# A graph network layer pair on eight cores: beta added to the adjacency tiles by an accumulating DMA, and a new order of the quads

**Profiler page.** How to read it: one execution, slowest core, us unless ns; L and a number is a source line. 1 busy time by engine, 2 the same in 40 slices (tenths; PEclk the granted TensorE clock), 3 DMA queues, 4 the chain that set the end, 5 groups by cost and what they waited for, 6 DMA issues and landing times.

```text
span 305.7 us, 3868 instructions; the slowest of 8 cores (301.8 to 305.7 us)
## 1 busy us (share of the span) xinstructions
PE 288.3 (94%) x1183; PEld 199.2 (65%) x1183; DVE 259.2 (85%) x375; ACT 189.6 (62%) x293; POOL 228.9 (75%) x149
## 2 busy tenths in 40 slices
PE   7689799979999999999999999999999999999991
PEld 7343355646877658766887668765887678866541
DVE  3478977999999995999999997999899989994734
ACT  4555614566576646867499736784597746943740
POOL 3466893999995667978889969979899969950302
PEclk9999799999999999999999999999999999999997
DMA  6999999998689879999799969999899989940001
GB/s 130 328 369 279 343 330 341 317 339 280 225 271 284 272 185 244 193 366 301 184 323 289 346 219 226 285 369 323 250 176 357 340 270 233 311 202 0 0 0 34
DMA packets 18165, 77.46 MB, mean 253 GB/s; under 512 B 2145, under 2 KB 2401, under 8 KB 14946
## 3 DMA queue, kind: packets, MB, share of 16 engines
q1 hardware_dynamic: 16560, 71.97, 74.9%
q10 hardware_dynamic: 1586, 5.26, 7.3%
HBM read 76.96 MB, written 0.26 MB: 253 GB/s over the span
## 4 chain that ended last, share of the span: by engine, by line
PE 60%; DMA 21%; DVE 6%; POOL 4%; ACT 3%; SPq 3%; issue 2%; POOLq 0%; DVEq 0%; ACTq 0%
DMA adj<-in_adj_t 21%; PE agg_ps L450 10%; PE agg_ps L437 9%; PE agg_ps L433 9%; PE agg_ps L434 9%; PE gate_agg_ps L541 8%; POOL tile_lo L1094 3%; DVE deg_ps L889 2%; PE scr L496 2%; PE scr L484 2%; PE logit_ps L433 2%; PE logit_ps L437 2%; PE logit_ps L434 2%; PE agg_ps L468 1%; SPq L390 1%
## 5 line engine op out<-in xcount | busy, mean ns | idle before, releaser
L1094 POOL TENSOR_TENSOR tile_lo<-adj,tile_hi 128x1024 fp32r<-128x1024 f32 x69 | 179.2, 2621 | 30.4 <-ACT tile_hi L678 30.4
L889 DVE TENSOR_TENSOR deg_ps<-deg_ps,adj 128x1024 f32<-128x1024 f32 x112 | 137.4, 1227 | 10.0 <-DMA adj<-in_adj_t 3.0
L678 ACT ACTIVATE tile_hi<-adj 128x1024 fp32r<-128x1024 f32 x89 | 92.8, 1055 | 39.9 <-DMA adj<-in_adj_t 20.5
L433 PE MATMUL agg_ps<-tile_hi,h_hi 128*128 128x512 f32 x178 | 74.9, 421 | 0.0
L450 PE MATMUL agg_ps<-adj,msg 128*128 128x512 f32 x148 | 68.6, 604 | 5.2 <-DMA adj<-in_adj_t 5.2
L437 PE MATMUL agg_ps<-tile_lo,h_hi 128*128 128x512 f32 x178 | 70.0, 393 | 1.6 <-DVE tile_lo L903 1.6
L434 PE MATMUL agg_ps<-tile_hi,h_lo 128*128 128x512 f32 x178 | 69.4, 390 | 0.0
L450 PEld LDWEIGHTS agg_ps<-adj,msg 128*128 128x128 f32 x148 | 27.8, 194 | 36.3 <-issue 28.4
L903 DVE TENSOR_TENSOR tile_lo<-adj,tile_hi 128x1024 fp32r<-128x1024 f32 x20 | 39.3, 1966 | 0.8 <-ACT tile_hi L678 0.8
L437 PEld LDWEIGHTS agg_ps<-tile_lo,h_hi 128*128 128x128 f32 x178 | 33.4, 188 | 10.1 <-DVE tile_lo L903 2.1
L434 PEld LDWEIGHTS agg_ps<-tile_hi,h_lo 128*128 128x128 f32 x178 | 33.5, 188 | 8.6 <-issue 2.4
(11 more groups left out here) (127 smaller groups left out, 340.4 us busy)
## 6 DMA issues: line engine op xcount, KB each, us to landing
adj<-in_adj_t SPq DMA_DIRECT2D x80, 512.0 KB, 12.3
adj<-in_adj_t SPq DMA_DIRECT2D x25, 1024.0 KB, 10.7
gate_adj<-in_adj_t ACTq DMA_DIRECT2D x10, 512.0 KB, 10.1
x<-in_x SPq DMA_DIRECT2D x3, 512.0 KB, 13.9
gate_adj<-in_adj_t SPq DMA_DIRECT2D x2, 512.0 KB, 8.1
x<-in_x SPq DMA_DIRECT2D x2, 256.0 KB, 3.9
w_sb<-in_weights SPq DMA_DIRECT2D x1, 384.0 KB, 15.3
out<-node_a SPq DMA_DIRECT2D x2, 128.0 KB, 1.7
```

The lines of the kernel that those rows point to most:

```text
L433: pe.matmul(dst, w_hi, m_hi, start=start, stop=False)
L678: act.activation(tile_hi[:, tile_slot(unit), :, :], adj_unit(b, k), ACT.Copy).then_inc(hi_ready, 1)
L889: dve.tensor_tensor(deg_ps[:, :, :], deg_ps[:, :, :], here, ALU.add).then_inc(deg_added, 1)
L1094: pool.tensor_tensor(tile_lo[:, s, :, :], adj_unit(b, k), tile_hi[:, s, :, :].bitcast(F32), ALU.subtract).then_inc(lo_pool_ready, 1)
```

**Starting point.**

| | before |
|---|---|
| time, median of 3 runs | 309.03 us (306.4 to 309.9) |
| span of the profiled execution, slowest core | 305.7 us (all cores 301.8 to 305.7) |
| TensorE busy | 288.3 us, 94% |
| VectorE busy | 259.2 us, 85% |
| GpSimd busy | 228.9 us, 75% |
| ScalarE busy | 189.6 us, 62% |
| DMA, SP queue, share of 16 engines | 74.9% |
| chain that ended last | PE 60%, DMA 21%, DVE 6%, POOL 4%, ACT 3% |

**Computes.**

```python
h = relu(layernorm(x))                                # x: 4096 x 128, adj: 4096 x 4096, fp32
inv_deg = 1.0 / (sum(adj, axis=1) + beta)
x = x + inv_deg[:, None] * (adj @ h + beta[:, None] * h) @ kernel + bias
h = relu(layernorm(x))
m = h @ W_msg + b_msg                                 # gated layer: the core's own rows alone
gates = sigmoid((m @ W_q) @ (m @ W_k).T / sqrt(128) + gate_bias) * adj * adj
x = x + layernorm(relu(concat(h, gates @ m) @ W_upd + b_upd)) * gamma + ln_beta
```

**Change tried.** For blocks 1 to 7 the four diagonal matmuls go. In their place GpSimd issues one DMA a block that adds the diagonal tile (beta on four 128 x 128 squares) to the squares of the block's own quad in the ring. Whoever reads the own quad then waits for this DMA instead of the load. The degrees then hold beta, so VectorE's addition of beta goes too. In blocks 2 to 6 the own quad is loaded and multiplied first, in plain fp32 (it was quad b in order, and units 14 and 15 were the native ones); in block 1 it comes last, in block 7 it is last by number. The count of native units stays 39.

```diff
-NATIVE = {b: (14, 15) for b in range(BLOCKS)}
+NATIVE = {b: (0, 1) for b in range(BLOCKS)}
 NATIVE[0] = tuple(range(UNITS))
 NATIVE[1] = (0, 1, 2, 3, 6, 9, 14, 15)
-NATIVE[2] = (4, 8, 12, 14, 15)
+NATIVE[2] = (0, 1, 6, 10, 14)
+NATIVE[BLOCKS - 1] = (14, 15)
+ORDER = {b: (b, *(q for q in range(QUADS) if q != b)) for b in range(BLOCKS)}
+ORDER[1] = tuple(q for q in range(QUADS) if q != 1) + (1,)
+ORDER[BLOCKS - 1] = tuple(range(QUADS))
...
-ACT_DIAGONAL = 8
+ACT_DIAGONAL = {b: (b - 1, 6) for b in range(1, BLOCKS)}
+ACT_DIAGONAL[2] = (2, 0)
+POOL_BETA = {b: 1 for b in range(1, BLOCKS)}
+POOL_BETA[1] = 13
+POOL_BETA[BLOCKS - 1] = 12
...
+def own(b, k):
+    return b > 0 and ORDER[b][k // PAIR] == b
...
             if kept(b, k):
                 eng.wait_ge(gate_adj_landed[k], 16)
+            elif b < BLOCKS and own(b, k):
+                eng.wait_ge(beta_landed, 16 * b)
...
+                if b >= 2 and k == 0:
+                    pe.wait_ge(msg_ready, b - 1)
                 for i in range(PAIR):
-                    c = k * PAIR + i
-                    start, stop = False, c == CHUNKS - 1
+                    c = chunk_of(b, k, i)
+                    start = b > 0 and k == 0 and i == 0
+                    stop = k == UNITS - 1 and i == PAIR - 1
...
-                    if k == 0:
-                        add_diagonal(b)
+                    if b == 0 and k == 0:
+                        add_diagonal()
...
+            def add_beta(b):
+                k = PAIR * ORDER[b].index(b)
+                for pr in range(1 if whole(b) else PAIR):
+                    ring_place, count = landed_count[b, k + pr]
+                    pool.wait_ge(adj_landed[ring_place], count)
+                pool.wait_ge(diagonal_ready, b + 1)
+                first = adj[:, place_of(b, k) % RING, 0, :]
+                squares = bass.AP(first.tensor, first.offset, [list(first.ap[0]), [W + P, QUAD], [1, P]])
+                pool.dma_start(squares, diagonal[:, :, :], accum_op=ALU.add).then_inc(beta_landed, 16)
...
             for b in range(BLOCKS):
                 for k in range(UNITS):
+                    if k == POOL_BETA.get(b):
+                        add_beta(b)
                     if (b, k) in LO_POOL:
                         adj_lo(b, k)
```

More of the change, by code:

```diff
@@ L92, in native, with chunk_of @@
     return k in NATIVE.get(b, ())
+def chunk_of(b, k, i):
+    return ORDER[b][k // PAIR] * QUAD + (k % PAIR) * PAIR + i
+def own(b, k):
+    return b > 0 and ORDER[b][k // PAIR] == b
 def epilogues(b, k):
@@ L216, in gnn_kernel @@
         diagonal_used = sem("diagonal_used")
+        beta_landed = sem("beta_landed")
         degrees_summed = sem("degrees_summed")
@@ L409, in _ @@
                 b, q = d // QUADS, d % QUADS
+                source = adj_t[b, ORDER[b][q]]
                 if whole(b):
                     if d:
-                        load_quad(b, q, adj_t[b, q])
+                        load_quad(b, q, source)
                 else:
                     for pr in range(2):
-                        load_unit(b, 2 * q + pr, adj_t[b, q][:, pr * PAIR:(pr + 1) * PAIR, :])
+                        load_unit(b, 2 * q + pr, source[:, pr * PAIR:(pr + 1) * PAIR, :])
                 if d in X_LOAD_AFTER_QUAD:
@@ L452, in neighbour_sums @@
                         if i == 0:
-                            if b == 1:
-                                pe.wait_ge(h_lo_ready, group_of(c) + 1)
+                            if b == 1 or b == 2 and k == 2:
+                                pe.wait_ge(h_lo_ready, GROUPS if b == 2 else group_of(c) + 1)
                             pe.wait_ge(hi_ready, SPLIT.index(unit) + 1)
@@ L459, in neighbour_sums, with add_diagonal @@
                 mm.then_inc(native_used if native(b, k) else split_used, 1)
[L461 to L466, removed]
+            def add_diagonal():
+                pe.wait_ge(diagonal_ready, 1)
+                pe.wait_ge(h_ready, 1)
                 for a in range(QUAD):
-                    mm = pe.matmul(sub(agg_ps[:, b % 2, :], a), msg[:, b * QUAD + a, :], diagonal[:, a, :], start=a == 0,
-                                   stop=False)
+                    mm = pe.matmul(sub(agg_ps[:, 0, :], a), msg[:, a, :], diagonal[:, a, :], start=a == 0, stop=False)
                 mm.then_inc(diagonal_used, 1)
@@ L680, in set_diagonal @@
             def set_diagonal(b):
-                if b:
-                    act.wait_ge(diagonal_used, b)
+                if b == 1:
+                    act.wait_ge(diagonal_used, 1)
+                elif b:
+                    act.wait_ge(beta_landed, 16 * (b - 1))
                 for a in range(QUAD):
@@ L733, in message_out @@
                     act.wait_ge(h_lo_ready, GROUPS)
-                act.wait_ge(native_used, max(n for n, (b, k) in enumerate(NATIVES) if k // 2 == e) + 1)
+                act.wait_ge(native_used, max(n for n, (b, k) in enumerate(NATIVES) if ORDER[b][k // PAIR] == e) + 1)
                 act.activation(nodes(msg, e), by_chunk(agg_ps[:, e % 2, :]), ACT.Copy).then_inc(msg_ready, 1)
@@ L793, in _ @@
                     adj_hi(b, k)
-                    if k == ACT_DIAGONAL and b < LAST:
-                        set_diagonal(b + 1)
+                    for later, place in ACT_DIAGONAL.items():
+                        if place == (b, k):
+                            set_diagonal(later)
                     for e, place in epilogues(b, k):
@@ L906, in inverse_degrees @@
             def inverse_degrees(e, sums):
[L908 to L911, removed]
+                if e == 0:
+                    dve.tensor_tensor(inv_deg[:, :], sums, cols_sb[:, 0:QUAD], ALU.add).then_inc(degrees_summed, 1)
+                    dve.wait_ge(degrees_summed, 1)
+                    dve.reciprocal(inv_deg[:, :], inv_deg[:, :]).then_inc(inv_ready, 1)
+                else:
+                    dve.reciprocal(inv_deg[:, :], sums).then_inc(inv_ready, 1)
                 dve.wait_ge(inv_ready, e + 1)
@@ L1103, in _ @@
             pool.wait_ge(rows_ready, 2)
+            pool.wait_ge(cols_landed, 16)
             for b in range(BLOCKS):
                 for k in range(UNITS):
+                    if k == POOL_BETA.get(b):
+                        add_beta(b)
                     if (b, k) in LO_POOL:
```

**Forecast.** From 77 to 280 us TensorE was taken to bound the kernel, with GpSimd and VectorE nearly as busy. 309.0 - 4.5 (diagonal matmuls gone) + 1.5 (waits for the DMA) = 306.0 us, range 300 to 315.

**Outcome.** The edit cost 10.9% of the run time.

The changed kernel takes 342.16 us (339.61 to 343.22), the one before 308.23 us in the same runs: ratio 1.109, 95% interval 1.1047 to 1.1132. It is 34 us slower, where 3 us faster was forecast and 315 us was the top of the range. Medians here are of all runs of a kernel; a ratio and its interval leave out a run that is over 1.5% above the kernel's fastest.

What follows compares the result with a forecast made beforehand.

Steps and rivals of the forecast that it cites:

- The diagonal matmuls bound TensorE: TensorE, blocks 1 to 7: seven of eight diagonal sets go, at most 6.3 us; five blocks, 4.5 us, counted on the path.
- The new order only moves work: All blocks: the number of plain fp32 units stays 39, so only their order changes; no time was added for it.
- The DMA lands in 5 to 7 us: Block starts: the 256 KB accumulating DMA takes 5 to 7 us, mostly hidden; 0.3 us wait for five blocks, 1.5 us.
- hardly any slack: GpSimd: with low parts up to unit 15, its 30 to 31 us of work nearly fill the 32 us period.
- the full ring of five tiles as its lead: Block ends: with five tiles in the ring GpSimd can be some 7 us ahead of TensorE, hiding most of the DMA.
- A wait costs what it lasts: Block starts: waits enter the sum at their length, 0.3 us for each of five blocks, with no term for lower clock.
- Who waits for the DMA: Each block's start: TensorE's first unit and VectorE's second degree sum wait behind the 256 KB DMA; 1.5 us in all.
- The strongest way to the other side: Five block starts: late GpSimd, landings of 8 us or more, TensorE waits 2.5 us each; 317 us; over 1% slower 0.28.

**Why the prediction was wrong.**

The main cause of the 34 us is that the whole machine waits for the accumulating DMA. With the same DMAs issued at the same places but nobody waiting (beta left out of blocks 1 to 7), the kernel takes 312.5 us; with the waits it takes 342.2. That puts some 30 us on the waits. Two reservations go with it. The unwaited DMA wrote 2 KB rows rather than 512 B squares; by the median it landed in 8.0 us, as the real one did in 7.8, but its longest landing was 8.5 us where the real one's was 12.3. And ScalarE made no diagonals for blocks 1 to 7 there; with these and the diagonal matmuls put back, and no DMA, the kernel took only 4.0 us more than without any beta.

- *The diagonal matmuls bound TensorE, and five of seven sets, 4.5 us, are on the path.* Right in size. In the new order with and without them the kernel takes 312.9 and 309.0 us: 4.0 us.
- *The new order only moves work.* Wrong by 4.5 us. With the new order alone, and beta still by matmuls, the kernel takes 312.9 us against 308.4. In the middle blocks it was free. It lost in two places. From the last block's projection to the tail TensorE took 32.1 us and not 29.6, on every core: the plain fp32 units had moved from block 6's end to its start, block 6's end and block 7's start were left to split units, GpSimd ran thirteen low parts in a row, 34.6 us, and TensorE waited for some of them (2.9 us in the whole kernel, most of it there). And from block 2's projection to block 3's it took 36.0 to 38.4 us and not 34.3: on the slowest core it waited 2.25 us for VectorE's gate product, with passes of 0.63 us in place of 0.39 behind that. Why the new order made that product late was not tested. So the order gave back all that leaving out the matmuls brought: without any beta at all the time is 309.0 us, as before. In this order, then, no shorter latency of the DMA could have made the kernel faster than it was.
- *The DMA lands in 5 to 7 us, and GpSimd is some 7 us ahead of TensorE, so 0.3 us of wait is left for each of five blocks, 1.5 us.* This is the step that failed. The landing was 7.8 us by the median and up to 12.3; and GpSimd issued it only 4.7 to 4.8 us before TensorE ran dry at the starts of blocks 4 to 6. The same prediction had said that GpSimd's 30 us of work left it hardly any slack, and then used the full ring of five tiles as its lead. TensorE waited 7.65, 2.62 and 3.14 us there on the slowest core, and at most 4.35 us on the others. With the issue moved three or four low parts earlier, for blocks 3 to 6, and nothing else, the kernel took 331.2 us, 11 us less.
- *A wait costs what it lasts.* It can cost more. On the slowest core TensorE ran at a granted clock of 0.56 and 0.55 behind two of the three gaps, and the eight passes that take 3.6 us at full clock took 6.54, 5.37 and 6.66: 7.8 us on top of the 13.4 us of these three waits. It was not so behind every gap: on other cores the eight passes took as little as 3.67 us.
- *Who waits for the DMA: TensorE's first unit and VectorE's second degree sum.* Incomplete. (It was VectorE's first sum, which reads the block's first two units at once.) One diagonal tile serves all blocks, so ScalarE waited 14.5 us in its order for the first DMA before it could refill it, with the message copies that TensorE needed behind it; TensorE stood for 9.05 us. The prediction had not followed the tile's reuse at all. With beta of blocks 1 and 2 back in matmuls TensorE was 8.9 us earlier after that point and the kernel took 335.8 us, 6.3 us less. Both this and the earlier issue together gave 323.5 us, against 324.8 if their gains simply add, so the two losses are separate.
- *The strongest way to the other side: landings of 8 us or more and 2.5 us of TensorE's wait at five block starts, 317 us.* Its mechanism, a DMA too late for TensorE at block starts, is the one that happened. It left out three terms of the above: the low clock behind the gaps, ScalarE's wait, and the order.

What stays open: how much of the 3.5 us that the unwaited DMAs cost is GpSimd's time for the issue and how much is traffic (on the slowest core it lies between the projections of blocks 2 and 3, and the middle blocks take 32.3 us with and without them); whether 512 B rows lengthen the longest landings; and what the last 11 us are, since with both earlier issue and matmuls in blocks 1 and 2 the kernel still took 323.5 us and not 312.5. An issue from unit 13 or 14, between the two places that were tried, was not run.

**What to carry to other kernels.**

A DMA between two engines' work on the same tile is a latency in the pipeline, not a transfer. Price it at its landing time under load, and compare that with the lead that its issuer really has at that place in the trace; where an engine is busy nine tenths of the time the depth of a ring is not its lead. Then follow its source tile and its target to everyone who must wait to reuse them, in each engine's own order. Before such a DMA is built, measure the new order with the work simply left out: here that bound was 309.0 us against 308.4, and it would have ended the matter.

**What the runs showed of the hardware.**

**Landing.** The 256 KB accumulating DMA took 4.2 to 12.3 us from issue to landing, 7.8 by the median, though its queue took only 4.4% of 16 engines' span of 340.1 us, which is 2.1 us for each of the seven. So most of its latency was not the time of its own packets. The Trainium skill, "DMA: Bandwidth & Descriptors", section "Anatomy of one DMA — SWDGE (gpsimd) path", fits such a DMA as about 2.0 us plus bytes over 436,000, an estimate of 2.6 us for this size. No landing here was that short, and beside the loads (DMA share 0.76 to 0.95 in three blocks) the measured median is three times it; the measurement decides.

**GpSimd's issue.** It was 1.3 us with 512 B squares as the target and 0.89 us with 2 KB rows.

**VectorE beside GpSimd.** A VectorE sum of two SBUF tiles, 1.23 us at its shortest, took 7.77 us while GpSimd ran five low parts; it began at 155.10 and ended at 162.87, 1.1 us after GpSimd's run (149.57 + 12.19 = 161.76). In the three other blocks with this arrangement the sum took 4.85, 6.29 and 6.99 us, and also ended 1.1 us after the run. The sums with one operand in PSUM kept their 1.23 us beside the same work. The Trainium skill, "SBUF — State Buffer", section "Who interferes with whom", says that a VectorE instruction with both inputs in SBUF contends with a GpSimd one that reads SBUF, and that a port pair they share is an exclusive lock. This trace agrees, and shows VectorE held off through the rest of a run of GpSimd instructions, not just one.

**The clock behind a gap.** Gaps of much the same length did not cost TensorE the same. Behind gaps of 2.78 and 3.30 us, on two cores, eight plain fp32 passes took 3.67 us; behind gaps of 2.96 and 3.14 us, on two others, 5.37 and 6.66 us, the last at a granted clock of 0.55.
